# Two cross-attention layers: the head of the pipeline with one PSUM bank per score chunk, and changed queue orders

## The chip, the cores and the metric

The kernel runs on one core of a Trainium2 chip. The metric is the device time of one execution in microseconds. Three runs of the kernel before took 77.45, 77.60 and 77.77 us, median 77.6.

## The reference

Two attention layers in a row, for 8 batches of 256 rows of `x` with 128 features and 512 rows of context with 64 features. All is float32.

```
# layer 0: softmax over the 256 query rows (axis 1), then a residual and a layer norm
q = x @ Wq + bq;  k = c @ Wk + bk;  v = c @ Wv + bv            # c: (8, 512, 64)
w = softmax(einsum('bte,bme->btm', q, k) / sqrt(128), axis=1)
y = einsum('btm,bme->bte', w, v) + x
x1 = (y - mean(y)) * rsqrt(var(y) + 1e-6) * gamma + beta
# layer 1: softmax over the 512 context rows, an output projection, and a residual
Q = x1 @ Wq + bq;  K = c @ Wk + bk;  V = c @ Wv + bv
a = softmax(einsum('bqh,bkh->bqk', Q, K) / sqrt(128), axis=-1)
out = x1 + einsum('bqk,bkh->bqh', a, V) @ Wo + bo
```

## The kernel before

The work is written by hand, engine by engine, with semaphores; no scheduler orders it. Each engine runs its own list of steps strictly in order: a step at the head of a queue that waits holds up all that stands behind it. The lists are loops over `i`, and each line `if_batch(step, i - k)` puts a step for batch `i - k` into pass `i`. The offsets differ by engine: batch 2's layer 0 scores are in pass 2 on TensorE (lines 547 to 578), its maxima in pass 3 on VectorE (lines 864 to 898), its exponentials in pass 0 on ScalarE (lines 687 to 706).

For layer 0 the weights are folded first: `W0` is the product of the two projection weights, so that `g0 = W0 x` (`mm_g0`, line 373) meets the context directly. A batch's steps are then:

- ScalarE's `round_g0` takes the high part of `g0`, VectorE's `low_g0` the low part, and ScalarE's `repeat_g0` copies the high part to the upper partitions. Batch 0 alone is computed without this split (`g0_f`).
- The context, transposed, is also split: VectorE's `round_cT_h1`, ScalarE's `round_cT_hl` ("cast" below) and GpSimd's `low_cT`. For batches 6 and 7 two casting loads of GpSimd do the first two.
- `mm_s0(b, h)` (line 386) writes the scores, in four chunks of 128 context rows by 256 queries, two chunks (h) to a PSUM bank: the banks `S0`. VectorE's `max0(b, h)` (line 755) takes the maxima of two chunks in one instruction, and ScalarE's `exp0(b, h)` (line 613) the exponentials and their sums, one instruction a chunk.
- VectorE's `invert_z0` inverts the sums, GpSimd's `divide_ctx` scales the context by them, `mm_rT` (line 503) multiplies it by the exponentials into bank 4, VectorE's `copy_rT` (line 845) takes the result out, `mm_y` (line 514) applies the value weights into bank 5, and VectorE's `add_x` and `variance` and GpSimd's `invert_std` prepare the norm. `norm(b, 0)` is on VectorE, `norm(b, 1)` on ScalarE.

Layer 1 follows four to five passes later: transpose (`mm_ynT`), `mm_g1`, `mm_s1` into the banks `S1`, maxima, exponentials, transposes, products, output.

Layer 1's own weights are folded in the head too, into corners of the banks `S1`: TensorE's `prepare_products` (line 358) and `prepare_values`, VectorE's `scale_weights` (line 729, in its pass 3, behind `low_g0(3)` and ahead of `max0(2, 1)`), TensorE's `prepare_bias`, VectorE's `scale_bias` and `add_bias_rows`, ScalarE's `copy_weights` (line 595). `mm_s1` for batch 0 waits for all of them (lines 436 to 438), since it overwrites those banks.

In the kernel before, `mm_s0(b, h)` waits for `exp0(b - 1, h)`, which reads the same bank.

Of the kernel before, what the change touches and what calls it, by code (L numbers as in the profile page):

```python
# [26 lines left out]
ALU = mybir.AluOpType  # L27
# [35 lines left out]
def build(nc, xT, xr, ctxT, ctx, packA, packB, wv0, residual, out):  # L63
    es = ExitStack()
    with es:
# [88 lines left out]
        pvalues, pbias = S1[:, 0, 128:128 + E], S1[L:2 * L, 0, 128:128 + E]  # L154
        pW1, pbg0, pbq1, pbg1 = S1[:, 1, 0:R], S1[0:R, 1, 128:129], S1[:, 1, 129:130], S1[0:R, 1, 130:131]
        pwarm = S0[:, 2]


        pa_in = sem("pa_in")
# [30 lines left out]

        g0_f_ready = sem("g0_f_ready")
        g0_mm, g0_h, g0_l, g0_ready = sem("g0_mm"), sem("g0_h"), sem("g0_l"), sem("g0_ready")
        s0_mm, nmax0_ready, w0_ready = two("s0_mm"), two("nmax0_ready"), two("w0_ready")
        rz0_ready, ctxz_ready = two("rz0_ready"), two("ctxz_ready")
        rT_mm, rT_ready, y_mm = two("rT_mm"), sem("rT_ready"), sem("y_mm")
# [60 lines left out]
        def _(pool):  # L256
# [66 lines left out]
            pool.memset(cT_h1[L:R, 3:8].bitcast(F32), 1.0).then_inc(bias_rows_late, 1)  # L323
            pool.memset(cT_h1[L:R, 0:1].bitcast(F32), 1.0).then_inc(bias_rows_late, 1)
            pool.wait_ge(bias_rows_late, 2)
            for i in range(-4, B + 5):
                if_batch(divide_ctx, i, 0)
                if_batch(invert_std, i - 2)
                if_batch(divide_ctx, i, 1)
                if_batch(residual1, i - 4)  # L330
                if_batch(low_cT, i + 2)
                if i == 1:
                    pool.wait_ge(res_in, 16)
                    pool.tensor_tensor(shift_bc[:, :], res_sb[:, 1], res_sb[:, 2], ALU.add).then_inc(shift_bc_ready, 1)
                if i == 2:
                    cast_cT_h1(5)
                if i == 3:
                    cast_cT_hl(5)

        @block.tensor  # L340
        def _(pe):
# [14 lines left out]
            keep_busy(WARM[1], pwarm)  # L356

            def prepare_products():
                pe.wait_ge(pb_in, 16)
                pe.wait_ge(prep_act, 1)  # L360
                pe.wait_ge(prep_dve, 2)
                t.matmul(pbq1, pb[:, B_WQ1:B_WQ1 + E], pb[:, B_BETA:B_BETA + 1], start=True, stop=True)
                t.matmul(pW1, pb[:, B_WQT1:B_WQT1 + E], pb[:, B_WKT1:B_WKT1 + R], start=True, stop=True).then_inc(prep_mm, 1)
# [20 lines left out]
                    keep_busy(WARM[2], pwarm)  # L384

            def mm_s0(b, h):
                if b >= 1:
                    pe.wait_ge(w0_ready[h], b)
                if b < FP:
                    pe.wait_ge(g0_f_ready, b + 1)  # L390
                    pe.wait_ge(cT_in[load_of(b)], 16)
                    if b == 0:
                        pe.wait_ge(bias_rows, 1)
                    for c in range(2 * h, 2 * h + 2):
                        last = t.matmul(S0[:, c], ctxT_sb[:, b * M + c * P:b * M + (c + 1) * P], g0_f[:, :], start=True, stop=True)
                    last.then_inc(s0_mm[h], 1)
                    return
                pe.wait_ge(g0_ready, b + 1 - FP)
                if b == 1:
                    pe.wait_ge(bias_rows, 2)  # L400
                if b == 3:
                    pe.wait_ge(bias_rows_late, 2)
                pe.wait_ge(cT_ready, b + 1)
                if b < EARLY:
                    pe.wait_ge(cT_ra, b)
                    pe.wait_ge(cT_r1, b + 1)
                else:
                    pe.wait_ge(cT_hl_cast[load_of(b)], 16)
                    pe.wait_ge(cT_h1_cast[load_of(b)], 16)
                for c in range(2 * h, 2 * h + 2):  # L410
                    t.matmul(S0[:, c], cT_hl[:, b, c * P:(c + 1) * P], g0_hh[:, b % 2], start=True, stop=False)  # L411
                    last = t.matmul(S0[:, c], cT_h1[:, b, c * P:(c + 1) * P], g0_lq[:, b % 2], start=False, stop=True)  # L412
                last.then_inc(s0_mm[h], 1)

            def mm_ynT(b):
# [18 lines left out]
            def mm_s1(b, n):  # L434
                pe.wait_ge(g1_ready, b + 1)
                if b == 0:
                    pe.wait_ge(prep_act, 3)
                    pe.wait_ge(prep_dve, ADDED)
                if b < FP:
                    pe.wait_ge(cT_ready, b + 1)  # L440
# [105 lines left out]

            for i in range(-1, B + 5):
                if_batch(mm_s0, i, 0)
                if i not in (0, 1):
                    if_batch(mm_g0, i + 1)  # L550
                if i == -1:
                    mm_g0(1)
                if i < B:
                    if_batch(mm_w1T, i - 6, 0)
                if_batch(mm_s1, i - 5, 1)
                if i >= B:
                    if_batch(mm_w1T, i - 6, 0)
                if_batch(mm_ynT, i - 4)
                if i < B + 4:
                    if_batch(mm_out, i - 7)  # L560
                if_batch(mm_s1, i - 5, 0)
                if i == B + 4:
                    mm_out(5)
                if i == 2:
                    prepare_products()
                if i == 3:
                    prepare_values()
                if_batch(mm_y, i - 2)
                if_batch(mm_s0, i, 1)
                if i == 0:  # L570
                    mm_g0(2)
                if_batch(mm_g1, i - 4)
                if_batch(mm_r1T, i - 6)
                if_batch(mm_rT, i - 1, 0)
                if_batch(mm_rT, i - 1, 1)
                if_batch(mm_w1T, i - 5, 1)
                if i == 3:
                    prepare_bias()
            mm_w1T(7, 0)
# [7 lines left out]
        def _(act):  # L587
# [25 lines left out]
            def exp0(b, h):  # L613

                act.wait_ge(nmax0_ready[h], b + 1)
                if b >= 2:
                    act.wait_ge(rT_mm[h], b - 1)
                    act.wait_ge(rz0_ready[h], b - 1)
                a.activation(w0[:, b % 2, 2 * h], S0[:, 2 * h], ACT.Exp, bias=nmax0[:, b % 2, 2 * h:2 * h + 1],  # L619
                             accum_out=z0[:, b % 2, 2 * h:2 * h + 1])  # L620
                a.activation(w0[:, b % 2, 2 * h + 1], S0[:, 2 * h + 1], ACT.Exp, bias=nmax0[:, b % 2, 2 * h + 1:2 * h + 2],  # L621
                             accum_out=z0[:, b % 2, 2 * h + 1:2 * h + 2]).then_inc(w0_ready[h], 1)

            def round_g1(b):
                act.wait_ge(g1_mm, b + 1)
# [61 lines left out]
            for i in range(-3, B + 4):  # L687
                if_batch(norm, i - 2, 1)
                if i == 2:
                    copy_weights()  # L690
                if_batch(round_g0, i + 3)
                if i == -2:
                    round_cT_hl(1)
                    repeat_g0(1)
                if_batch(copy_r1T, i - 5)
                if_batch(copy_w1T, i - 4)
                if_batch(copy_ynT, i - 2)
                if_batch(exp0, i + 2, 0)
# [5 lines left out]
                if_batch(exp0, i + 2, 1)  # L704
                if 2 <= i + 4 < EARLY:
                    round_cT_hl(i + 4)
            copy_r1T_7(1)
            copy_r1T_7(0)
# [4 lines left out]
        def _(dve):  # L713
# [41 lines left out]
            def max0(b, h):  # L755
                dve.wait_ge(s0_mm[h], b + 1)
                if b >= 2:
                    dve.wait_ge(w0_ready[h], b - 1)
                v.tensor_reduce(nmax0[:, b % 2, 2 * h:2 * h + 2], S0[:, 2 * h:2 * h + 2], AX.X, ALU.max,  # L759
                                negate=True).then_inc(nmax0_ready[h], 1)  # L760

            def invert_z0(b, h):
                dve.wait_ge(w0_ready[h], b + 1)
# [99 lines left out]

            for i in range(-1, B + 6):
                if_batch(repeat_g1, i - 6)
                if_batch(variance, i - 4)
                if i == 5:
                    scale_bias()
                if_batch(copy_rT, i - 3)
                if_batch(norm, i - 5, 0)  # L870
                if_batch(invert_z1, i - 7)
                if_batch(max0, i - 1, 0)
                if_batch(copy_w1T, i - 7)
                if_batch(invert_z0, i - 2, 1)
                if_batch(max1, i - 6, 1)
                if i < B + 5:
                    if_batch(write_out, i - 8)
                if i > 1:
                    if_batch(low_g0, i)
                if i == 4:  # L880
# [3 lines left out]
                if_batch(max1, i - 6, 0)  # L884
                if i == B + 5:
                    write_out(5)
                if_batch(max0, i - 1, 1)
                if i == -1:
                    round_cT_hl(0)
                if_batch(add_x, i - 3)  # L890
                if_batch(invert_z0, i - 1, 0)
                if_batch(low_g1, i - 5)
                if i == 5:
                    add_bias_rows()
                if i < 4:
                    if_early(round_cT_h1, i + 1)
                if i == 0:
                    low_g0(1)
            copy_w1T(7)
            write_out(6)  # L900
            invert_z1(7)
# [49 lines left out]
```

## Time and profile before

| | |
|---|---|
| median of three runs | 77.6 us |
| the profiled execution | 78.09 us |
| its span, first to last instruction | 76.2 us |
| TensorE busy | 70.7 us (93%) |
| VectorE busy | 60.8 us (80%) |
| ScalarE busy | 55.7 us (73%) |
| GpSimd busy | 43.7 us (57%) |
| granted clock of TensorE | 1.000 |

PE is TensorE, PEld its weight loads, DVE VectorE, ACT ScalarE, POOL GpSimd. Times are microseconds from the start of the span. A matmul in float32 stands as two instructions. An exponential with a sum stands as an ACTIVATE and a read of the accumulator. The share of an engine over the whole span says little here, since the head, the steady passes and the tail have different limits.

### The profile page before, as it was taken

The page shows a single profiled execution, that of the slowest core. Times are in us where ns is not written, and L with a number is a line of the kernel's source. Part 1 is how long each engine was busy: PE and PEld are TensorE (multiplying, and loading weights), DVE is VectorE, ACT ScalarE, POOL GpSimd, SP SyncE. Part 2 cuts the span into 40 slices and gives each one's busy share as a digit, 9 for nine tenths or more (in the row PEclk, how much of TensorE's full clock was granted, in tenths as well). Part 3 has the DMA queues.
Part 4 walks back from the last instruction along what each step waited for, and adds up shares of the span by engine and source line. Part 5 has one row for each costly group of instructions (what it writes and reads, how often), then busy time and mean ns, then how long its engine had stood idle before and what let it go on. Part 6 is the DMA issues. An engine that isn't in the chain of part 4 may idle for free.

```text
span 76.2 us, 1721 instructions
## 1 busy us (share of the span) xinstructions
PE 70.7 (93%) x434; PEld 51.7 (68%) x434; DVE 60.8 (80%) x180; ACT 55.7 (73%) x161; POOL 43.7 (57%) x84
## 2 busy tenths in 40 slices
PE   4999789999989969999999999999999989999970
PEld 3757474978758638688569947856976758486940
DVE  4456868599988899999968995976988988797640
ACT  3316899999999967999995987475278694939420
POOL 5938339386998949967964745652830890510200
DMA  0798889999934040000000020020002020100222
GB/s 11 241 256 243 223 245 311 181 266 182 322 101 131 0 138 4 0 0 0 0 0 9 0 69 0 0 69 4 0 14 63 0 73 0 46 23 0 77 69 69
DMA packets 5943, 6.55 MB, mean 86 GB/s; under 512 B 621, under 2 KB 4526, under 8 KB 5934
## 3 DMA queue, kind: packets, MB, share of 16 engines
q1 hardware_dynamic: 5550, 5.72, 28.5%
q0 software_dynamic: 160, 0.52, 2.3%
q10 hardware_dynamic: 224, 0.20, 0.8%
q8 instruction: 4, 0.07, 0.4%
q14 instruction: 5, 0.04, 0.2%
HBM read 5.39 MB, written 1.05 MB: 85 GB/s over the span
## 4 chain that ended last, share of the span: by engine, by line
PE 66%; ACT 16%; DVE 8%; issue 6%; DVEq 0%; ACTq 0%
PE WT L459 10%; PE WT L511 10%; PE bank L477 8%; PE S L445 5%; PE S L446 5%; PE S L347 4%; PE bank L432 4%; ACT w L621 4%; ACT w L619 4%; PE bank L535 4%; ACT g_hh L611 3%; PE bank L382 3%; PE WT L523 3%; ACT cT_hl L659 3%; DVE nmax L759 3%
## 5 line engine op out<-in xcount | busy, mean ns | idle before, releaser
L511 PE MATMUL WT<-w,ctxz 128*65 128x256 f32 x64 | 15.3, 381 | 0.0
L511 PEld LDWEIGHTS WT<-w,ctxz 128*65 128x65 f32 x64 | 8.4, 137 | 5.2 <-issue 1.2
L759 DVE TENSOR_REDUCE nmax<-S 128x2 f32<-128x512 f32 x16 | 10.9, 682 | 1.0 <-PE S L412 0.8
L273 POOL TENSOR_TENSOR ctxz<-ctx_sb,rz 128x130 f32<-128x130 f32 x16 | 7.2, 449 | 7.4 <-DVE rz L766 7.2
L639 ACT ACTIVATE w<-S,nmax 128x512 f32<-128x512 f32 x16 | 11.0, 687 | 0.2 <-DVE nmax L792 0.2
L792 DVE TENSOR_REDUCE nmax<-S 128x1 f32<-128x512 f32 x16 | 10.8, 677 | 0.2 <-PE S L446 0.2
L264 POOL TENSOR_TENSOR cT_hl<-ctxT_sb,cT_h 64x512 fp32r<-64x512 f32 x8 | 10.1, 1264 | 1.6 <-DVE cT_h L843 1.6
L646 ACT ACTIVATE w1T<-WT 128x512 f32<-128x512 f32 x8 | 4.8, 597 | 8.3 <-PE WT L459 8.3
L302 POOL TENSOR_TENSOR x1b<-x1g,bias_bc 128x256 f32<-128x256 f32 x8 | 5.8, 726 | 7.8 <-DVE o_sb L815 7.5
L459 PE MATMUL WT<-ident,w 128*128 128x128 f32 x64 | 9.7, 276 | 0.0
L411 PE MATMUL S<-g_hh,cT_hl 128*128 128x256 f32 x28 | 8.7, 332 | 1.0 <-ACT w L621 0.7
L459 PEld LDWEIGHTS WT<-ident,w 128*128 128x128 f32 x64 | 7.5, 140 | 3.1 <-issue 1.8
L619 ACT ACTIVATE w<-S,nmax 128x256 f32<-128x256 f32 x16 | 7.5, 471 | 0.5 <-DVE nmax L759 0.2
L445 PE MATMUL S<-cT_hl,g_hh 128*128 128x512 f32 x16 | 7.8, 489 | 0.0
L621 ACT ACTIVATE w<-S,nmax 128x256 f32<-128x256 f32 x16 | 7.5, 470 | 0.0
L412 PE MATMUL S<-g_lq,cT_h 97*128 97x256 f32 x28 | 7.3, 282 | 0.0
L411 PEld LDWEIGHTS S<-g_hh,cT_hl 128*128 128x128 f32 x28 | 5.3, 190 | 2.3 <-ACT w L621 1.9
L477 PE MATMUL bank<-w1T,ctx_sb 128*64 128x256 f32 x48 | 6.5, 391 | 0.3 <-issue 0.3
L446 PE MATMUL S<-cT_h,g_lq 97*128 97x512 f32 x16 | 6.4, 398 | 0.0
L283 POOL TENSOR_SCALAR var_eps<-mv 128x2 f32<-128x2 f32 x8 | 1.6, 197 | 7.9 <-DVE mv L777 7.8
L805 DVE COPY w1T<-WT 128x512 f32<-128x512 f32 x8 | 5.4, 677 | 0.8 <-PE WT L459 0.8
L298 POOL TENSOR_TENSOR x1g<-yn,res_sb 128x256 f32<-128x256 f32 x8 | 5.9, 735 | 0.0
(99 smaller groups left out, 165.0 us busy)
## 6 DMA issues: line engine op xcount, KB each, us to landing
out<-o_sb SPq DMA_DIRECT2D x7, 128.0 KB, 1.8
ctx_sb<-in_ctx SPq DMA_DIRECT2D x4, 130.0 KB, 4.0
ctx_sb<-in_ctx SPq DMA_DIRECT2D x2, 260.0 KB, 8.8
xT_sb<-in_xT SPq DMA_DIRECT2D x4, 128.0 KB, 3.6
x_sb<-in_xr SPq DMA_DIRECT2D x4, 128.0 KB, 4.0
xT_sb<-in_xT SPq DMA_DIRECT2D x2, 256.0 KB, 6.8
ctxT_sb<-in_ctxT SPq DMA_DIRECT2D x2, 256.0 KB, 7.8
x_sb<-in_xr SPq DMA_DIRECT2D x2, 256.0 KB, 8.9
```

The lines of the kernel that those rows point to most:

```text
L264: pool.tensor_tensor(cT_hl[0:L, b], ctxT_sb[0:L, b * M:(b + 1) * M], cT_h1[0:L, b].bitcast(F32), ALU.subtract).then_inc(cT_ready, 1)
L411: t.matmul(S0[:, c], cT_hl[:, b, c * P:(c + 1) * P], g0_hh[:, b % 2], start=True, stop=False)
L445: t.matmul(S1[:, n], g1_hh[:, b % 2, n * P:(n + 1) * P], cT_hl[:, b], start=True, stop=False)
L446: t.matmul(S1[:, n], g1_lq[:, b % 2, n * P:(n + 1) * P], cT_h1[:, b], start=False, stop=True).then_inc(s1_mm[n], 1)
L459: last = t.transpose(WT[:, n, c], w1[:, b % 2, n, c * P:(c + 1) * P], ident[:, :])
L477: last = t.matmul((R1T_5 if b == 5 else R1T)[half], ctx_sb[:, b, c, 0:L], w1T[:, b % 2, c], start=(c < 2), stop=(c >= 2))
L511: last = t.matmul(RT, ctxz[:, b % 2, c], w0[:, b % 2, c], start=(c == 0), stop=(c == NM - 1))
L619: a.activation(w0[:, b % 2, 2 * h], S0[:, 2 * h], ACT.Exp, bias=nmax0[:, b % 2, 2 * h:2 * h + 1], accum_out=z0[:, b % 2, 2 * h:2 * h + 1])
L621: a.activation(w0[:, b % 2, 2 * h + 1], S0[:, 2 * h + 1], ACT.Exp, bias=nmax0[:, b % 2, 2 * h + 1:2 * h + 2], accum_out=z0[:, b % 2, 2 * h ...
L639: a.activation(w1[:, b % 2, n], S1[:, n], ACT.Exp, bias=nmax1[:, b % 2, n:n + 1], accum_out=z1[:, b % 2, n:n + 1]).then_inc(w1_ready[n], 1)
L759: v.tensor_reduce(nmax0[:, b % 2, 2 * h:2 * h + 2], S0[:, 2 * h:2 * h + 2], AX.X, ALU.max, negate=True).then_inc(nmax0_ready[h], 1)
L792: v.tensor_reduce(nmax1[:, b % 2, n:n + 1], S1[:, n], AX.X, ALU.max, negate=True).then_inc(nmax1_ready[n], 1)
```

## The change

Batch 0's four score chunks go to four banks (`S0A`, bank 4, `S0B`, bank 5), each with its own maximum (`max0_0`) and its own exponential (`exp0_0`). Batch 1's scores go to layer 1's banks `S1`, so `mm_s0(1, h)` no longer waits for batch 0's exponentials. `prepare_products`, which writes into one of these banks, moves to the end of its pass and waits for batch 1's exponentials. ScalarE's cast of batch 1 moves ahead of `round_g0(1)`, its cast of batch 5 and `copy_weights` move, and some steps of VectorE and GpSimd change places.

```diff
+        S0_0 = [S0A[:, 0:T], bank4[:, 0:T], S0B[:, 0:T], bank5[:, 0:T]]
+        S0_1 = [S1[:, c // 2, (c % 2) * T:(c % 2 + 1) * T] for c in range(NM)]
+        def s0_chunk(b, c):
+            return S0_0[c] if b == 0 else S0_1[c] if b == 1 else S0[:, c]
...
@@ GpSimd
-            for i in range(-4, B + 5):
+            low_cT(1)
+            low_cT(0)
+            for i in range(0, B + 5):
                 if_batch(divide_ctx, i, 0)
+                if i == 2:
+                    low_cT(4)
+                    divide_ctx(2, 1)
                 if_batch(invert_std, i - 2)
-                if_batch(divide_ctx, i, 1)
+                if i != 2:
+                    if_batch(divide_ctx, i, 1)
                 if_batch(residual1, i - 4)
-                if_batch(low_cT, i + 2)
+                if i != 2:
+                    if_batch(low_cT, i + 2)
@@ TensorE
             def prepare_products():
+                pe.wait_ge(w0_ready[1], 2)
...
             def mm_s0(b, h):
-                if b >= 1:
+                if b == 2:
+                    pe.wait_ge(w0_ready[0], 1)
+                    pe.wait_ge(w0_ready[1], 1)
+                if b >= 3:
                     pe.wait_ge(w0_ready[h], b)
...
-                    for c in range(2 * h, 2 * h + 2):
-                        last = t.matmul(S0[:, c], ctxT_sb[:, b * M + c * P:b * M + (c + 1) * P], g0_f[:, :], start=True, stop=True)
-                    last.then_inc(s0_mm[h], 1)
+                    for c, done in ((2 * h, s0_first[h]), (2 * h + 1, s0_mm[h])):
+                        t.matmul(s0_chunk(0, c), ctxT_sb[:, c * P:(c + 1) * P], g0_f[:, :], start=True, stop=True).then_inc(done, 1)
...
-                if i == 2:
-                    prepare_products()
                 if i == 3:
                     prepare_values()
                 if_batch(mm_y, i - 2)
...
                 if_batch(mm_w1T, i - 5, 1)
+                if i == 2:
+                    prepare_products()
@@ ScalarE
+            def exp0_0(c):
+                h, second = c // 2, c % 2
+                act.wait_ge((nmax0_first[h], nmax0_ready[h])[second], 1)
+                last = a.activation(w0[:, 0, c], s0_chunk(0, c), ACT.Exp, bias=nmax0[:, 0, c:c + 1], accum_out=z0[:, 0, c:c + 1])
+                if second:
+                    last.then_inc(w0_ready[h], 1)
...
                 if_batch(norm, i - 2, 1)
                 if i == 2:
+                    round_cT_hl(5)
+                if i == 3:
                     copy_weights()
+                if i == -2:
+                    round_cT_hl(1)
                 if_batch(round_g0, i + 3)
                 if i == -2:
-                    round_cT_hl(1)
+                    exp0_0(0)
                     repeat_g0(1)
+                    exp0_0(1)
+                    exp0_0(2)
+                    exp0_0(3)
...
-                if 2 <= i + 4 < EARLY:
+                if 2 <= i + 4 < EARLY - 1:
                     round_cT_hl(i + 4)
@@ VectorE
+            def max0_0(h, second):
+                c = 2 * h + second
+                dve.wait_ge((s0_first[h], s0_mm[h])[second], 1)
+                v.tensor_reduce(nmax0[:, 0, c:c + 1], s0_chunk(0, c), AX.X, ALU.max,
+                                negate=True).then_inc((nmax0_first[h], nmax0_ready[h])[second], 1)
...
                 if_batch(repeat_g1, i - 6)
+                if i > 5:
+                    if_batch(norm, i - 5, 0)
                 if_batch(variance, i - 4)
...
-                if_batch(norm, i - 5, 0)
+                if i == 5:
+                    norm(0, 0)
                 if_batch(invert_z1, i - 7)
-                if_batch(max0, i - 1, 0)
+                if i == 2:
+                    invert_z0(0, 1)
+                if i > 1:
+                    if_batch(max0, i - 1, 0)
...
+                if i == 5:
+                    add_bias_rows()
                 if i > 1:
                     if_batch(low_g0, i)
...
                 if_batch(low_g1, i - 5)
-                if i == 5:
-                    add_bias_rows()
...
                 if i == 0:
+                    max0_0(0, 0)
                     low_g0(1)
+                    max0_0(0, 1)
+                    max0_0(1, 0)
+                    max0_0(1, 1)
```

## Rows read from the trace of the kernel before

**Rows 1.** Busy time by stage; columns as its second line says.
```profile
core 0: us, PE busy (x) PEld busy (x) DVE busy (x) ACT busy (x) POOL busy (x), PEclk, DMA share, GB/s
10.00:15.00 5.00, 4.67 (x31) 3.48 (x29) 3.43 (x10) 4.85 (x16) 2.70 (x5) 1.00 1.00 253
...
28.60:70.00 41.40, 41.12 (x266) 30.02 (x268) 36.74 (x106) 31.46 (x91) 23.12 (x46) 1.00 0.06 17
```
**Rows 2.** The chain that ended last: start us, us, engine, tile, line.
```profile
28.19 0.34 DVE yn L834
...
28.58 0.44 PE bank L425 x2
```
**Rows 3.** Timeline of ScalarE: start, us, line, operation, out<-in, [idle before].
```profile
6.81 0.56 ACT L611 ACTIVATE g_hh<-bank,bg_high,high_g 97x256 fp32r<-97x256 f32 x1 [0.60 <-PE bank L382]
7.39 0.63 ACT L659 ACTIVATE cT_hl<-ctxT_sb 64x512 fp32r<-64x512 f32 x1
7.93 0.41 ACT L663 ACTIVATE g_hh<-g_hh 64x256 fp32r<-64x256 f32 x1
8.57 0.47 ACT L619 ACTIVATE w<-S,nmax 128x256 f32<-128x256 f32 x1 [0.23 <-DVE nmax L759]
...
9.93 0.48 ACT L621 ACTIVATE w<-S,nmax 128x256 f32<-128x256 f32 x1
...
10.52 0.63 ACT L659 ACTIVATE cT_hl<-ctxT_sb 64x512 fp32r<-64x512 f32 x1
...
16.82 0.47 ACT L619 ACTIVATE w<-S,nmax 128x256 f32<-128x256 f32 x1
...
22.69 0.25 ACT L597 ACTIVATE Wvo<-S 64x128 f32<-64x128 f32 x1
22.97 0.27 ACT L598 ACTIVATE Wvo<-S 64x128 f32<-64x128 f32 x1
...
26.84 0.49 ACT L654 ACTIVATE yn<-y,shift,rstd 128x128 f32<-128x128 f32 x1
```
**Rows 4.** Timeline of TensorE, in the head.
```profile
6.56 2.11 PE L395 MATMUL S<-g_f,ctxT_sb 65*128 65x256 f32 x8
...
9.64 0.38 PE L411 MATMUL S<-g_hh,cT_hl 128*128 128x256 f32 x1 [0.54 <-ACT w L621]
...
13.19 0.35 PE L411 MATMUL S<-g_hh,cT_hl 128*128 128x256 f32 x1 [0.16 <-ACT g_hh L663]
...
14.18 0.28 PE L362 MATMUL S<-pb 128*128 128x1 f32 x2
14.31 0.44 PE L363 MATMUL S<-pb 128*128 128x97 f32 x2
14.59 0.64 PE L523 MATMUL WT<-wv_sb,rT 65*128 65x128 f32 x4
...
17.09 0.47 PE L411 MATMUL S<-g_hh,cT_hl 128*128 128x256 f32 x1
...
18.48 0.71 PE L523 MATMUL WT<-wv_sb,rT 65*128 65x128 f32 x4
...
27.14 0.56 PE L445 MATMUL S<-cT_hl,g_hh 128*128 128x512 f32 x1
```
**Rows 5.** Timeline of VectorE, in the head.
```profile
7.85 0.69 DVE L759 TENSOR_REDUCE nmax<-S 128x2 f32<-128x512 f32 x1
...
15.42 0.48 DVE L747 SCALAR_TENSOR_TENSOR g_lq<-bank,bg,g_hh 97x256 fp32r<-97x256 f32 x1 [0.71 <-ACT g_hh L611]
15.82 0.15 DVE L731 TENSOR_TENSOR bq1b<-S,pb 128x1 f32<-128x1 f32 x1
...
16.11 0.68 DVE L759 TENSOR_REDUCE nmax<-S 128x2 f32<-128x512 f32 x1
16.70 0.41 DVE L786 TENSOR_TENSOR y<-WT,x_sb 128x256 f32<-128x256 f32 x1
...
18.04 0.39 DVE L849 COPY rT<-WT 65x256 f32<-65x256 f32 x1
```

More of the change, by code:

```diff
@@ L192, in build @@
         g0_mm, g0_h, g0_l, g0_ready = sem("g0_mm"), sem("g0_h"), sem("g0_l"), sem("g0_ready")
+        s0_first, nmax0_first = two("s0_first"), two("nmax0_first")
         s0_mm, nmax0_ready, w0_ready = two("s0_mm"), two("nmax0_ready"), two("w0_ready")
@@ L386, in mm_s0 @@
             def mm_s0(b, h):
-                if b >= 1:
+                if b == 2:
+                    pe.wait_ge(w0_ready[0], 1)
+                    pe.wait_ge(w0_ready[1], 1)
+                if b >= 3:
                     pe.wait_ge(w0_ready[h], b)
-                if b < FP:
+                if b == 0:
                     pe.wait_ge(g0_f_ready, b + 1)
                     pe.wait_ge(cT_in[load_of(b)], 16)
-                    if b == 0:
-                        pe.wait_ge(bias_rows, 1)
-                    for c in range(2 * h, 2 * h + 2):
-                        last = t.matmul(S0[:, c], ctxT_sb[:, b * M + c * P:b * M + (c + 1) * P], g0_f[:, :], start=True, stop=True)
-                    last.then_inc(s0_mm[h], 1)
+                    pe.wait_ge(bias_rows, 1)
+                    for c, done in ((2 * h, s0_first[h]), (2 * h + 1, s0_mm[h])):
+                        t.matmul(s0_chunk(0, c), ctxT_sb[:, c * P:(c + 1) * P], g0_f[:, :], start=True, stop=True).then_inc(done, 1)
                     return
@@ L402, in mm_s0 @@
                     pe.wait_ge(bias_rows_late, 2)
-                pe.wait_ge(cT_ready, b + 1)
+                pe.wait_ge(cT_ready, 1 if b == 1 else b + 1)
                 if b < EARLY:
@@ L410, in mm_s0 @@
                 for c in range(2 * h, 2 * h + 2):
-                    t.matmul(S0[:, c], cT_hl[:, b, c * P:(c + 1) * P], g0_hh[:, b % 2], start=True, stop=False)
-                    last = t.matmul(S0[:, c], cT_h1[:, b, c * P:(c + 1) * P], g0_lq[:, b % 2], start=False, stop=True)
+                    t.matmul(s0_chunk(b, c), cT_hl[:, b, c * P:(c + 1) * P], g0_hh[:, b % 2], start=True, stop=False)
+                    last = t.matmul(s0_chunk(b, c), cT_h1[:, b, c * P:(c + 1) * P], g0_lq[:, b % 2], start=False, stop=True)
                 last.then_inc(s0_mm[h], 1)
@@ L439, in mm_s1 @@
                 if b < FP:
-                    pe.wait_ge(cT_ready, b + 1)
+                    pe.wait_ge(cT_ready, 2)
                     pe.wait_ge(cT_r, b + 1)
@@ L618, in exp0 @@
                     act.wait_ge(rz0_ready[h], b - 1)
-                a.activation(w0[:, b % 2, 2 * h], S0[:, 2 * h], ACT.Exp, bias=nmax0[:, b % 2, 2 * h:2 * h + 1],
+                a.activation(w0[:, b % 2, 2 * h], s0_chunk(b, 2 * h), ACT.Exp, bias=nmax0[:, b % 2, 2 * h:2 * h + 1],
                              accum_out=z0[:, b % 2, 2 * h:2 * h + 1])
-                a.activation(w0[:, b % 2, 2 * h + 1], S0[:, 2 * h + 1], ACT.Exp, bias=nmax0[:, b % 2, 2 * h + 1:2 * h + 2],
+                a.activation(w0[:, b % 2, 2 * h + 1], s0_chunk(b, 2 * h + 1), ACT.Exp, bias=nmax0[:, b % 2, 2 * h + 1:2 * h + 2],
                              accum_out=z0[:, b % 2, 2 * h + 1:2 * h + 2]).then_inc(w0_ready[h], 1)
+            def exp0_0(c):
[4 more added lines that the diff above has]
+                    last.then_inc(w0_ready[h], 1)
             def round_g1(b):
@@ L697, in _ @@
                 if_batch(copy_ynT, i - 2)
-                if_batch(exp0, i + 2, 0)
+                if i > -2:
+                    if_batch(exp0, i + 2, 0)
                 if_batch(exp1, i - 3, 1)
@@ L703, in _ @@
                     if_batch(repeat_g0, i + 3)
-                if_batch(exp0, i + 2, 1)
-                if 2 <= i + 4 < EARLY:
+                if i > -2:
+                    if_batch(exp0, i + 2, 1)
+                if 2 <= i + 4 < EARLY - 1:
                     round_cT_hl(i + 4)
@@ L758, in max0 @@
                     dve.wait_ge(w0_ready[h], b - 1)
-                v.tensor_reduce(nmax0[:, b % 2, 2 * h:2 * h + 2], S0[:, 2 * h:2 * h + 2], AX.X, ALU.max,
+                scores = S1[:, h].rearrange("p (c t) -> p c t", c=2) if b == 1 else S0[:, 2 * h:2 * h + 2]
+                v.tensor_reduce(nmax0[:, b % 2, 2 * h:2 * h + 2], scores, AX.X, ALU.max,
                                 negate=True).then_inc(nmax0_ready[h], 1)
+            def max0_0(h, second):
[3 more added lines that the diff above has]
+                                negate=True).then_inc((nmax0_first[h], nmax0_ready[h])[second], 1)
             def invert_z0(b, h):
@@ L869, in _ @@
                 if_batch(copy_rT, i - 3)
-                if_batch(norm, i - 5, 0)
+                if i == 5:
+                    norm(0, 0)
                 if_batch(invert_z1, i - 7)
-                if_batch(max0, i - 1, 0)
+                if i == 2:
+                    invert_z0(0, 1)
+                if i > 1:
+                    if_batch(max0, i - 1, 0)
                 if_batch(copy_w1T, i - 7)
-                if_batch(invert_z0, i - 2, 1)
+                if i > 2:
+                    if_batch(invert_z0, i - 2, 1)
                 if_batch(max1, i - 6, 1)
@@ L886, in _ @@
                     write_out(5)
-                if_batch(max0, i - 1, 1)
+                if i > 1:
+                    if_batch(max0, i - 1, 1)
                 if i == -1:
```

## Prediction

> **What bounds the kernel now.** I read the busy time by stage first, then the chain that ended last, then the timelines of TensorE, ScalarE and VectorE up to 29 us. By stage, ScalarE is the full engine early: 4.85 of 5 us between 10 and 15, where GpSimd has 2.70; from 28.60 to 70.00 TensorE is busy 41.12 of 41.40 us [rows 1]. So the end is set by when TensorE enters that dense stretch: a microsecond won or lost before 28.6 reaches the end one to one, and nothing after it can give a loss back. The chain says which piece of work opens the stretch: VectorE's first half of layer 0's norm of batch 1 (28.19), then the transpose on TensorE at 28.58 [rows 2]. Before that the chain is mostly ScalarE's: from the exponential at 8.57 on it hardly stands still [rows 3].
>
> **The change part by part.** All starts are those of the profiled execution, whose span is 76.2 us and whose own time is 78.09, so 1.89 us lie around the span; the median of the runs is 77.6, 0.49 below it. I work out the shift on the profiled execution and put it on the median.
>
> *Four banks, maximum and exponential by chunk.* Batch 0's four products are eight instructions from 6.56 to 8.67 [rows 4]; at 0.22 each the last six take 1.32, so chunk 0 is there at 7.35 instead of both halves at about 7.8 and 8.7. A maximum over 128x256 is in no row. Its bounds are 0.15 (the operation on one element per partition at 15.82) and the 0.69 of the 128x512 one; I take 0.41, the addition over 128x256 out of PSUM at 16.70 [rows 5], and 0.34 as its step. With 0.05 and 0.03 for the hand-overs (the 512-wide maximum ended at 7.85 + 0.69 = 8.54 and its exponential began at 8.57), the first exponential starts at 7.35 + 0.05 + 0.41 + 0.03 = 7.84, against 8.57. But the repeat of batch 1's high part now stands behind it, not in the idle time before it. The queue is: exponential alone 0.59 (9.93 to 10.52), repeat 0.44 (0.41 and a hand-over), two exponentials at 0.45 (8.57 to 9.93 is three of them), the last 0.59 [rows 3]: 7.84 + 2.52 = 10.36, against 10.52. The four smaller maxima with batch 1's low part among them (0.34 x 4 + 0.40 = 1.76 from 7.40) end near 9.2, ahead of the exponentials that want them. Gain on ScalarE: 0.16. With the bounds of the maximum it is from 0.4 gained to 0.1 lost.
>
> That row says that splitting is worth 0.16 here. The Trainium skill (Perfetto Trace Analysis, Optimizing Scalar/DVE Operations) says that breaking up instructions may let work finish sooner if ScalarE and VectorE are not saturated but cause bubbles elsewhere. Read for the first exponential alone that would be the whole 0.73, and the sum below would be 0.57 lower, 78.0; the condition is not met on ScalarE (4.85 of 5), so I keep 0.16.
>
> *Cast of batch 1 moved.* 0.63 on ScalarE [rows 3] now goes ahead of batch 1's high part, into its idle 0.60 before 6.81. It costs about 0.05 there and is in the sum above.
>
> *Batch 1's scores in layer 1's banks.* They need not wait for batch 0's exponentials: the idle 0.54 before 9.64 goes [rows 4]. TensorE is then ahead by that and more, an estimated 0.5 to 1.0, but batch 2's scores wait for ScalarE's repeat, which ran right before 13.19 and comes 0.16 earlier: start 13.03. What TensorE won before it, it waits for there.
>
> *The products for layer 1 moved to the end of that pass.* This is the costly part. They were between 14.18 and 14.59 (0.41), their last result at 14.31 + 0.44 = 14.75 [rows 4]. They now stand behind the products with batch 1's weights. From 13.19 to 17.09 is 3.90, less 0.41 is 3.49: these end at 13.03 + 3.49 = 16.52, and the moved products give their result 0.57 after (14.18 to 14.75): 17.09. VectorE's queue was not changed to follow. scale_weights is still right behind the low part of batch 3 and ahead of the second maximum of batch 2. It started at 15.82 without waiting [rows 5]; it would be reached at 15.66 and now waits until 17.12. Queued behind it are: the maximum at 16.11, the addition at 16.70, the cast for batch 4, the statistics of batch 0 and the copy at 18.04, all in one queue. The maximum goes from 16.11 to 17.41, 1.30 later. ScalarE's second exponential of batch 2 (16.82) waits for it to 18.13, and with it stand about 1.5 us of idle ScalarE, since its next cast is behind that exponential; TensorE's product with the value weights (18.48) waits for the copy to about 19.8. Bounds of this term: 0, if all of it lay beside other work, and 1.45, the whole wait.
>
> *From there to 28.6.* Batch 3 and 4 repeat the round ScalarE, VectorE, TensorE with little idle, so 1.30 goes along. Two things change it. ScalarE's copy of the output weights, 22.69 to 23.24, 0.55 [rows 3], now comes one pass later, so the norm of batch 1 (26.84) is 1.30 - 0.55 later by ScalarE alone. The norm's VectorE half and the statistics make layer 1's first product g1 late by the full 1.30, and ScalarE waits about 0.3 for that: 26.84 + 0.75 + 0.3 = 27.9. The weight copy then stands behind it: 0.40 for the norm, 0.55: 28.85. Layer 1's first scores (27.14 [rows 4]) wait for this copy, as they overwrite the bank it reads; they start at about 28.95 and take 0.63. The transpose that stood at 28.58 starts at 29.55.
>
> *Other orders.* VectorE's norm now ahead of the variance, and the bias rows ahead of the low part: they take away the wait before 28.58, where the chain had VectorE [rows 2]; worth up to 27.77 (27.14 + 0.63) against 28.58, so 0.81, if ScalarE's copy were not last. Here it is last, so they count 0. GpSimd's low cast of batch 4, ahead of two steps of its queue, has 2.70 of 5 us to hide in [rows 1] and lies beside the stall. GpSimd's two casting loads stay last in their passes and are wanted by batch 6 alone, past 28.6. On the load queue of SyncE nothing moves.
>
> The sum: 29.55 - 28.58 = 0.97, and by the one to one of the dense stretch about 1.0: profiled 79.1, median 78.6. The likeliest case's own range, from the chunk maximum (0.3 either way) and from what the rounds between 18 and 28 absorb or add (0.3), is 78.1 to 79.2.
>
> **The rivals.**
>
> *Faster.* The place is between 27.1 and 28.6. If the 1.30 is taken up before that (0.55 of the weight copy, the waits of 0.54 and of the transposes), the weight copy ends before 27.1 and the early norm lets the transpose go at 27.77: 0.65 to 0.81 gained, 76.9. It decides from the weight copy being done by 27.1. For it: the chain's VectorE row at 28.19 is the only wait of TensorE worth naming there, and it goes. Against it: a ScalarE at 4.85 of 5 has nothing to absorb 1.3 with. Chance 0.17.
>
> *No change.* The stall is real but half hidden: 1.30 less 0.55 less the 0.81 of the norm, near 0, with the weight copy beside other work; 77.6, up to 78.0. For it: these three terms stand in the same queues. Against: the weight copy must still be done before layer 1's first scores. Chance 0.14.
>
> *Slower by more.* TensorE gets idle times of 0.5 to 1.0 (before 13.03), 1.5 (before 19.8) and 0.8 (before 28.95). The granted clock is 1.00 in all stretches read, past the idle 0.54 too [rows 1, 4]. If it fell to its lower level in one 5 us stretch, some 4 us of products would take twice as long, less what the idle covers: 79.5 to 82. The Trainium skill (TensorE: Matmul & The Clock Gate, Part 1) says that the clock falls from 2.4 to 1.2 GHz when the engine is not kept busy. By that rule it could; no row here shows it falling. Chance 0.07.
>
> **How the numbers follow.** The forecast has the rest, 0.62; predicted 78.6. About 0.5% (0.39 us) is what a measurement of this kernel can tell from no change. The forecast's range lies above 78.0, so slower has 0.62 + 0.07 = 0.69, the same 0.14, faster 0.17. The range takes in the forecast, the no-change case and the lower part of the last one, and leaves out the faster case: 77.3 to 79.4.
>
> **What would show it.** In the changed profile: ScalarE's first exponential near 7.84 and its cast of batch 2 near 10.4 (right) or near 9.8 (the split is worth more). VectorE idle about 1.4 us before scale_weights, with TensorE named as releaser; if that wait is under 0.5, the main step is wrong. ScalarE idle about 1.5 us before the second exponential of batch 2, and TensorE before the product with the value weights of batch 1. Layer 1's first scores released by ScalarE's weight copy, after 28.5; if they start near 27 the rival is right. After that TensorE dense, with the same length to the end as before (76.2 - 28.6 = 47.6); if that length differs by more than 0.3, the one to one is wrong.

## The result, and the profile after

The changed kernel ran four times beside the kernel before: 78.77 and 79.05 us with a granted clock of 1.00 over the whole span, and 80.64 and 80.95 us with a mean clock of 0.977, against 77.45 to 77.77 before. The ratio, 1.0156 with an interval of 1.0105 to 1.0208, is of the first two, as in the other two the clock fell for a while and a fourth execution of the kernel before, at 80.14, was slow too. 1.0156 of the 77.6 before is 78.8. So the change made the kernel slower by 1.2 us with the full clock (forecast: 1.0), and by about 3 us when the clock fell. The profile shown is of the execution of 80.95 (span 79.1).

TensorE, VectorE and ScalarE in the changed kernel, by stage (columns as in [rows 1]):
```profile
10.00:15.00 5.00, 3.90 (x23) 2.69 (x23) 3.37 (x10) 4.85 (x15) 2.57 (x5) 1.00 1.02 283
15.00:20.00 5.00, 3.65 (x23) 2.80 (x22) 2.95 (x12) 3.07 (x11) 2.91 (x5) 1.00 1.00 307
20.00:25.00 5.00, 4.79 (x20) 3.51 (x21) 3.49 (x14) 4.22 (x13) 4.00 (x10) 0.66 0.07 17
...
30.64:72.00 41.36, 40.83 (x262) 29.83 (x262) 36.52 (x104) 30.98 (x90) 23.23 (x47) 1.00 0.06 17
```
The same stretch after 15 in the kernel before:
```profile
15.00:20.00 5.00, 5.00 (x34) 4.08 (x33) 4.55 (x17) 4.83 (x16) 3.90 (x9) 1.00 1.05 229
```
ScalarE, the full engine of the head, is still at 4.85 between 10 and 15, as in [rows 1], and then falls to 3.07 of 5 us, where it had 4.83; TensorE falls from 5.00 to 3.65. Something stops both after 15. From 20 to 25 the clock is 0.66 in the mean.

VectorE's timeline of the changed kernel (start, us, engine, line, operation, tiles, idle before and its releaser) shows what stops them; the counterpart is [rows 5]:
```profile
7.50 0.42 DVE L801 TENSOR_REDUCE nmax<-S 128x1 f32<-128x256 f32 x1 [1.11 <-PE S L413]
...
15.36 0.48 DVE L781 SCALAR_TENSOR_TENSOR g_lq<-bank,bg,g_hh 97x256 fp32r<-97x256 f32 x1 [0.57 <-ACT g_hh L628]
17.54 0.16 DVE L765 TENSOR_TENSOR bq1b<-S,pb 128x1 f32<-128x1 f32 x1 [1.69 <-PE S L378]
...
17.84 0.68 DVE L794 TENSOR_REDUCE nmax<-S 128x2 f32<-128x512 f32 x1
...
19.77 0.39 DVE L891 COPY rT<-WT 65x256 f32<-65x256 f32 x1
```
scale_weights started without a wait in [rows 5]. Now it waits 1.69 for the moved products on TensorE (L378), and the maximum and the copy of rT behind it start 1.73 later than in [rows 5], at 17.84 and 19.77.

ScalarE of the changed kernel, against [rows 3]:
```profile
7.96 0.47 ACT L645 ACTIVATE w<-S,nmax 128x256 f32<-128x256 f32 x1 [0.51 <-DVE nmax L801]
...
10.47 0.63 ACT L684 ACTIVATE cT_hl<-ctxT_sb 64x512 fp32r<-64x512 f32 x1
...
12.62 0.41 ACT L688 ACTIVATE g_hh<-g_hh 64x256 fp32r<-64x256 f32 x1
...
18.55 0.47 ACT L636 ACTIVATE w<-S,nmax 128x256 f32<-128x256 f32 x1 [1.88 <-DVE nmax L794]
```
The first exponential is 0.61 earlier, the cast of batch 2 only 0.05; then the second exponential of batch 2 waits 1.88 for VectorE's maximum.

TensorE of the changed kernel, against [rows 4]:
```profile
13.28 0.36 PE L428 MATMUL S<-g_hh,cT_hl 128*128 128x256 f32 x1 [0.96 <-DVE cT_h L885]
...
17.06 0.44 PE L378 MATMUL S<-pb 128*128 128x97 f32 x2
...
20.21 0.71 PE L540 MATMUL WT<-wv_sb,rT 65*128 65x128 f32 x4 [1.55 <-DVE rT L891]
20.68 0.43 PE L428 MATMUL S<-g_hh,cT_hl 128*128 128x256 f32 x1
20.91 0.42 PE L429 MATMUL S<-g_lq,cT_h 97*128 97x256 f32 x1
21.12 0.42 PE L428 MATMUL S<-g_hh,cT_hl 128*128 128x256 f32 x1
21.34 0.41 PE L429 MATMUL S<-g_lq,cT_h 97*128 97x256 f32 x1
21.55 3.22 PE L528 MATMUL WT<-w,ctxz 128*65 128x256 f32 x8
...
30.64 0.47 PE L462 MATMUL S<-cT_hl,g_hh 128*128 128x512 f32 x1 [0.38 <-issue]
...
31.19 0.39 PE L442 MATMUL bank<-ident,yn 128*128 128x128 f32 x2
```
The value product of batch 1 waits 1.55, the third engine on which the same wait appears. After it the score products stand 0.21 to 0.23 apart, where they stood 0.12 to 0.19 apart in the kernel before (18.95 to 19.50), and the eight products behind them take 3.22 us, 1.89 there. The granted clock by the microsecond in the same trace (columns as in [rows 1]):
```profile
19.00:20.00 1.00, 0.00 (x0) 0.00 (x0) 1.00 (x6) 0.98 (x5) 1.00 (x2) 1.00 0.78 292
20.00:21.00 1.00, 0.79 (x6) 0.79 (x7) 0.97 (x4) 0.97 (x3) 0.82 (x2) 0.91 0.01 4
21.00:22.00 1.00, 1.00 (x6) 0.81 (x6) 0.86 (x3) 0.97 (x5) 0.84 (x4) 0.50 0.07 16
...
24.00:25.00 1.00, 1.00 (x7) 0.76 (x6) 0.10 (x2) 0.57 (x1) 0.81 (x4) 0.88 0.26 57
```
0.50 is 1.2 GHz. The engine had stood idle for 1.55 us and was busy without a gap while the clock was low. That costs 3.22 - 1.89 = 1.33 on the eight products and about 0.3 on the four before them, 1.6 together, most of the 1.9 that lie between the means of the two pairs of times (80.80 and 78.91).

### The profile page after: what moved, and what is told of

It reads as the page before. It is cut to its first block, busy times and chain, and to the rows that moved or that the text cites. A ratio compares the mean times of both kernels' runs of the same rounds, so it can differ in the third digit from the quotient of the medians.

```text
span 79.1 us, 1724 instructions
## 1 busy us (share of the span) xinstructions
PE 72.0 (91%) x434; PEld 52.6 (67%) x434; DVE 60.4 (76%) x182; ACT 55.8 (71%) x161; POOL 43.3 (55%) x84
## 4 chain that ended last, share of the span: by engine, by line
PE 70%; DVE 15%; ACT 6%; issue 5%; DVEq 0%; ACTq 0%
PE WT L528 15%; PE WT L476 7%; PE bank L494 5%; PE S L462 5%; PE WT L540 4%; PE bank L397 4%; PE S L361 4%; PE S L463 4%; PE S L428 3%; PE bank L449 3%; PE S L429 3%; PE bank L552 3%; DVE nmax L834 3%; ACT w L645 3%; PE bank L442 2%
## 5 line engine op out<-in xcount | busy, mean ns | idle before, releaser
L528 PE MATMUL WT<-w,ctxz 128*65 128x256 f32 x64 | 16.6, 407 | 0.1
L528 PEld LDWEIGHTS WT<-w,ctxz 128*65 128x65 f32 x64 | 9.1, 148 | 6.2 <-issue 2.3
L794 DVE TENSOR_REDUCE nmax<-S 128x2 f32<-128x512 f32 x14 | 9.6, 683 | 1.1 <-PE S L429 0.9
L636 ACT ACTIVATE w<-S,nmax 128x256 f32<-128x256 f32 x14 | 6.6, 471 | 2.3 <-DVE nmax L794 2.2
L638 ACT ACTIVATE w<-S,nmax 128x256 f32<-128x256 f32 x14 | 6.6, 470 | 0.0
L540 PE MATMUL WT<-wv_sb,rT 65*128 65x128 f32 x32 | 5.0, 277 | 1.6 <-DVE rT L891 1.6
L540 PEld LDWEIGHTS WT<-wv_sb,rT 65*128 65x128 f32 x32 | 4.7, 191 | 2.3 <-DVE rT L891 1.7
```

The source lines that it names most:

```text
L528: last = t.matmul(RT, ctxz[:, b % 2, c], w0[:, b % 2, c], start=(c == 0), stop=(c == NM - 1))
L540: last = t.matmul(Y[:, n], rT[:, b % 2, n * P:(n + 1) * P], wv0_sb[:, :], start=True, stop=True)
L794: v.tensor_reduce(nmax0[:, b % 2, 2 * h:2 * h + 2], scores, AX.X, ALU.max, negate=True).then_inc(nmax0_ready[h], 1)
```

## The experiments

Theories at the start: (A) the moved products hold VectorE's queue at scale_weights, and that alone is the loss; (B) the loss is elsewhere in the change (banks, casts, the weight copy a pass later). Later ones are named where they come up. The moment at which the inputs land moves the head by up to 0.9 us from execution to execution (layer 0's first product is copied at 4.86 to 5.77 in the traces), so traces of different kernels are compared by differences within each.

**The changed kernel again.** No edit.

> The changed kernel once more, for a profile with the clock at its upper level and for how often the clock falls. Theory T (VectorE's queue stands behind scale_weights, and that delay is carried to the end): 78.8 to 79.0 with the clock at 1.00, with layer 1's first scores at 28.9 to 29.3 us of the span. Rival U (the loss comes with the falling clock alone): with the clock at 1.00 throughout no slower than 78.0.

80.1 to 80.78 in four executions, ratio 1.0343 (1.0278 to 1.0408), each with a mean clock of 0.976 to 0.978, so this ratio is of the fallen clock and not to be set beside 1.0156. No execution kept the full clock, so T and U were not told apart here; the runs below do that. With the first four, the clock fell in 6 of 8.

**scale_weights follows the products.** VectorE's queue alone is changed:
```diff
+                if i == 4:
+                    scale_weights()
                 if i > 1:
                     if_batch(low_g0, i)
...
-                if i == 3:
-                    scale_weights()
```

> The changed kernel with scale_weights moved on VectorE from pass 3 (ahead of max0(2, 1)) to pass 4 (ahead of low_g0(4)); all else as changed. Theory T: the wait of 1.7 us on VectorE goes, 77.2 to 77.7, 1.2 to 1.6 below the changed kernel, and the idle 1.5 us of TensorE before the second value product goes. Rival U (the loss comes from copy_weights, which now comes a pass later and holds up layer 1's first scores): stays at 78.4 or above.

77.46, ratio 0.9952 (0.9919 to 0.9984). scale_weights starts at 18.52 without a wait, and TensorE has none of over 0.24 us between 13 and 34. One step moved in one queue gives back the whole loss and turns the change into a gain.

**The products back.** In TensorE's loop, in the changed kernel:
```diff
+                if i == 2:
+                    prepare_products()
                 if i == 3:
                     prepare_values()
...
-                if i == 2:
-                    prepare_products()
```

> The changed kernel with prepare_products put back to its old place on TensorE, ahead of mm_y(0) in pass 2, still behind its wait for batch 1's exponentials. Theory T: the same gain by the other end of the same wait, 77.2 to 77.8; TensorE waits under 0.2 us at the products. Rival V (the move was needed, since TensorE would stand at the products for batch 1's exponentials): 78.3 or above, with a TensorE wait of 0.5 us or more at that line.

77.2, ratio 0.9913 (0.9872 to 0.9954). The other end of the same wait, and the same verdict; TensorE does not stand at the products for batch 1's exponentials, so V falls and the move was not needed. VectorE's timeline of this kernel, scale_weights without a wait:
```profile
14.82 0.48 DVE L781 SCALAR_TENSOR_TENSOR g_lq<-bank,bg,g_hh 97x256 fp32r<-97x256 f32 x1 [0.57 <-ACT g_hh L628]
15.22 0.15 DVE L765 TENSOR_TENSOR bq1b<-S,pb 128x1 f32<-128x1 f32 x1
```
The gain did not arrive whole: from batch 2's scores to batch 1's transpose the trace has 14.51 us (before: 28.58 - 13.19 = 15.39, 0.88 more), but from those scores to the end it has 62.57, only 0.44 less than the 63.01 before. TensorE now waits further on:
```profile
32.87 0.63 PE L476 MATMUL WT<-ident,w 128*128 128x128 f32 x4 [0.24 <-DVE rT L891]
```

**The products late, nothing else.** The kernel before, with that one move:
```diff
-                if i == 2:
-                    prepare_products()
                 if i == 3:
                     prepare_values()
...
+                if i == 2:
+                    prepare_products()
                 if i == 3:
                     prepare_bias()
```

> The kernel before with only prepare_products moved to the end of its pass 2. Theory T: this one move makes the kernel before 1.0 to 1.6 us slower (78.6 to 79.2), with VectorE waiting about 1.4 us at scale_weights. Rival U: it costs under 0.4 us (77.2 to 78.0), since ScalarE and TensorE take the delay up before layer 1 starts.

79.08 to 79.11 in four executions with the full clock (0.996 to 1.00), ratio 1.0159 (1.0100 to 1.0218): the loss of the whole change, from this one move. The clock fell in the other two, 80.73 and 80.88. VectorE's timeline of this kernel:
```profile
16.81 0.16 DVE L731 TENSOR_TENSOR bq1b<-S,pb 128x1 f32<-128x1 f32 x1 [1.56 <-PE S L363]
```
and TensorE's:
```profile
19.48 0.71 PE L523 MATMUL WT<-wv_sb,rT 65*128 65x128 f32 x4 [1.54 <-DVE rT L849]
...
29.59 0.44 PE L425 MATMUL bank<-ident,yn 128*128 128x128 f32 x2 [0.64 <-DVE yn L834]
```
From the transpose to the end: 77.2 - 29.59 = 47.61, against 76.2 - 28.58 = 47.62 before. A loss ahead of that transpose reaches the end one to one. With theory A shown from three sides, B falls as the cause of the loss.

**The idle time filled.** Ten extra products of zeros, whose result nobody reads, in the idle time before the value product of the changed kernel:
```diff
                 if i == 3:
                     prepare_values()
+                    pe.wait_ge(prep_dve, 4)
+                    keep_busy(10, S1[:, 1, 256:512])
```

> The changed kernel with ten products of zeros on TensorE behind prepare_values in pass 3, where it stands idle for 1.5 us; they write into a part of the bank S1 that nothing reads then. Theory C (the idle time of TensorE before the second value product is what lets its clock fall from 20 us on): clock at 1.00 in nearly all executions, 78.6 to 79.1, so 1.5 below the executions with the fallen clock, although work is added. Rival D (the clock falls for a reason outside that stretch): as often at 0.978 and 80.1 or more as the changed kernel.

78.65 to 79.31 in six executions, clock 0.997 to 1.00 in all, ratio 1.0149 (1.0117 to 1.0182). TensorE of this kernel:
```profile
17.81 1.26 PE L361 MATMUL S<-warm 128*128 128x256 bf16 x10
...
19.53 0.71 PE L540 MATMUL WT<-wv_sb,rT 65*128 65x128 f32 x4 [0.46 <-DVE rT L893]
...
20.55 1.89 PE L528 MATMUL WT<-w,ctxz 128*65 128x256 f32 x8
...
28.32 0.47 PE L462 MATMUL S<-cT_hl,g_hh 128*128 128x512 f32 x1
```
The stall is as long as before (VectorE waits 1.70 at scale_weights), but the eight products take 1.89 again. So the fall of the clock was a second cost behind the same idle time, and with the clock held the change loses the same 1.2. The stall takes more than that from the changed kernel: undone, it gives 1.6 to 1.9 (1.0156 against 0.9952 and 0.9913), as it also hid what the rest of the change gains.

**And the weight copy a pass earlier.** On ScalarE, on top of the last one, against my step that this copy holds layer 1's first scores:
```diff
                 if i == 2:
-                    round_cT_hl(5)
-                if i == 3:
                     copy_weights()
+                    round_cT_hl(5)
```

> e4 with copy_weights put back into ScalarE's pass 2, ahead of the cast of batch 5. My prediction's step (layer 1's first scores wait for the weight copy, which came a pass later): 0.4 to 0.6 below e4, 78.1 to 78.5, with these scores starting near 28.4. Rival (ScalarE or VectorE holds them up as long anyway): within 0.15 of e4.

79.21, ratio 1.0188 (1.0154 to 1.0223): no gain, as the rival had it. With batch 2's scores at 12.62 and 12.60, layer 1's first scores start at 28.01 instead of 28.32, batch 1's transpose at 28.66 instead of 28.86, but GpSimd's low cast for batch 6 starts at 31.61 instead of 31.59, and TensorE's transposes for batch 0's second weights at 34.48 instead of 34.46. The copy was last by no more than 0.3; right behind it stood something else. That this lay in VectorE's queue or GpSimd's is not shown.

**The norm early for batch 1 alone**, in the kernel before, as the change has it for that batch:
```diff
                 if_batch(repeat_g1, i - 6)
+                if i == 6:
+                    norm(1, 0)
                 if_batch(variance, i - 4)
...
-                if_batch(norm, i - 5, 0)
+                if i != 6:
+                    if_batch(norm, i - 5, 0)
```

> The kernel before with one move alone: VectorE's norm of batch 1 ahead of the variance of batch 2. The prediction's step (the wait of TensorE before 28.58 goes, up to 0.81, and reaches the end one to one): 76.7 to 77.0 and the transpose near 27.8. Rival (VectorE and GpSimd are full behind it and take part of it back): 77.1 to 77.4, with new waits of TensorE between 31 and 38 us.

78.29, ratio 1.0058 (1.0026 to 1.0090): slower, which neither theory had, though the transpose that the chain named as the opener of the dense stretch [rows 2] starts 0.92 earlier, at 27.66 (0.77 counted from batch 2's scores, 13.04 here). The gain is taken back on TensorE at batch 6's scores:
```profile
32.98 0.36 PE L411 MATMUL S<-g_hh,cT_hl 128*128 128x256 f32 x1 [0.55 <-ACT g_hh L663]
```
ScalarE's repeat, the releaser named, was over at 31.95 + 0.42 = 32.37. What ended last is on GpSimd, in the same trace:
```profile
28.12 0.19 POOL L283 TENSOR_SCALAR var_eps<-mv 128x2 f32<-128x2 f32 x1 [1.24 <-DVE mv L777]
...
30.82 0.73 POOL L302 TENSOR_TENSOR x1b<-x1g,bias_bc 128x256 f32<-128x256 f32 x1
31.50 1.26 POOL L264 TENSOR_TENSOR cT_hl<-ctxT_sb,cT_h 64x512 fp32r<-64x512 f32 x1
```
The norm ahead of the variance makes VectorE's mean and variance later; GpSimd waits 1.24 for them (0.99 in the kernel before), and its low cast of batch 6 stands behind that and ends at 32.76.

**The low cast of batch 6 first.** The last one, and on GpSimd:
```diff
-                if_batch(residual1, i - 4)
+                if i != 4:
+                    if_batch(residual1, i - 4)
                 if_batch(low_cT, i + 2)
+                if i == 4:
+                    residual1(0)
```

> e7 (the kernel before with the norm of batch 1 early) with one more move: GpSimd's low_cT(6) ahead of residual1(0) in its pass 4. In e7 TensorE had its transpose 0.9 us earlier and stood 0.55 us before batch 6's scores at 32.98, where low_cT(6) ended at 32.76. Theory G (GpSimd's queue took the gain back): that wait falls under 0.2, as ScalarE's repeat was done at 32.37, and the time is 0.3 to 0.5 below e7, 77.7 to 78.0 beside it and 0 to 0.4 below the kernel before. Rival H (VectorE, full from 24 to 39 us, holds the rest anyway): within 0.15 of e7, the wait moves to the next value product or transpose.

77.87, ratio 1.0008 (0.9987 to 1.0029): 0.4 back, so GpSimd was what held batch 6. But no gain: TensorE now waits for VectorE at the next place.
```profile
33.72 0.63 PE L462 MATMUL WT<-ident,w 128*128 128x128 f32 x4 [0.44 <-DVE rT L852]
```

**The products back and the norm early for batch 1 alone**, in the changed kernel: the products as above, and in VectorE's loop the norm of all other batches behind the copy of rT again.
```diff
-                if i > 5:
-                    if_batch(norm, i - 5, 0)
+                if i == 6:
+                    norm(1, 0)
...
-                if i == 5:
-                    norm(0, 0)
+                if i != 6:
+                    if_batch(norm, i - 5, 0)
```

> The kernel with prepare_products put back (e2), and VectorE's norm ahead of the variance for batch 1 alone, as the kernel before has it from batch 2 on. In e2 TensorE waits 0.24 us for copy_rT at 32.9, since from batch 2 on the norm now stands ahead of that copy. Theory N (the early norm is worth its place once, and costs in every later pass): 76.8 to 77.1, 0.2 to 0.4 below e2. Rival M: the same as e2 within 0.15, as TensorE has other waits there.

77.16, ratio 0.9909 (0.9876 to 0.9942): the wait for the copy of rT goes, the time stays, as rival M had it. GpSimd's low cast (30.43 + 1.27 = 31.70) and ScalarE's repeat (31.66) end right ahead of batch 6's scores at 31.91.

**The best one.** The last kernel with the low cast of batch 6 first, as above.

> e5 (changed kernel, products back, norm early once) with low_cT(6) ahead of residual1(0). In e5 the low cast ended at 31.70 and ScalarE's repeat at 31.66, both just ahead of batch 6's scores, so Theory G gives little: 0 to 0.15 below e5, 77.0 to 77.2, since ScalarE's chain stands there at the same time. It is also to tell what the four banks and layer 1's banks are worth in the head, by its distance to e8: by the prediction's step 0.16.

76.91, ratio 0.9875 (0.9844 to 0.9905), better than both kernels. With the same two edits the kernel before stood at 1.0008, so the rest of the change is worth about 1.0 once the products are back, where 0.16 was expected. The intervals of this kernel and the last (0.9909) overlap, so that step is not clear of noise. TensorE of this kernel has no wait at the place of the 0.44:
```profile
32.10 0.36 PE L431 MATMUL S<-g_hh,cT_hl 128*128 128x256 f32 x1
...
33.29 0.63 PE L479 MATMUL WT<-ident,w 128*128 128x128 f32 x4
```

**Where the 1.0 is: VectorE's bias rows, done alone and undone alone.** First into the kernel that stood at 1.0008:
```diff
+                if i == 5:
+                    add_bias_rows()
                 if i > 1:
                     if_batch(low_g0, i)
...
                 if_batch(low_g1, i - 5)
-                if i == 5:
-                    add_bias_rows()
```

> The kernel before with layer 1's norm of batch 1 early, batch 6's low cast ahead of the residual (as in the run before), and one more part of the change: VectorE's two bias rows (0.29 each) stand ahead of the low part of batch 5, where VectorE waits 0.49 for ScalarE at 23.60, and no longer in its full queue at 25.76. Theory V (from 25 on VectorE is the full engine, and the wait of 0.44 at 33.72 for the copy of rT is what is left of its queue): 0.65 leaves the full stretch, 0.49 of it falls into the wait, so the copy of rT comes about 0.5 earlier, the 0.44 goes, and the time falls to about 77.4 (ratio 0.993 to 0.996). Rival W (the 0.96 between this kernel and the best one lies in the head, in the four banks and the moved casts): the wait at 33.72 changes little and the time stays at 77.8 to 77.9 (ratio 0.999 to 1.002).

77.37, ratio 0.9955 (0.9927 to 0.9983): 0.5% gained, as theory V had it. ScalarE's high part right ahead of the rows starts at 23.05, and at 23.01 in the kernel that stood at 1.0008, so the starts behind it can be compared; batch 2's scores, at 12.58 and 12.93, would be a worse mark, as the 0.35 between them is gone by then without any edit. The two rows now lie where VectorE waited 0.49:
```profile
23.24 0.29 DVE L744 TENSOR_TENSOR bias_bc<-S,shift_bc 64x128 f32<-64x128 f32 x1
23.56 0.30 DVE L745 TENSOR_TENSOR bias_bc<-S,shift_bc 64x128 f32<-64x128 f32 x1
23.89 0.48 DVE L750 SCALAR_TENSOR_TENSOR g_lq<-bank,bg,g_hh 97x256 fp32r<-97x256 f32 x1
```
The copy of rT ahead of the transposes comes 0.40 earlier (32.77 instead of 33.17). One part of V was wrong: the wait for it stays, 0.47. Batch 6's scores came earlier too (31.69 instead of 32.13), so queue and waiter moved together. Then the reverse edit, in the best kernel.

> The best kernel so far (76.9) with the two bias rows of VectorE back behind the low part of layer 1's first product, the one edit undone. Theory V: VectorE's queue is 0.5 to 0.6 later from 25.8 on, the transposes at 33.29 wait for the copy of rT again, and the time rises by 0.4 to 0.6, to about 77.4 (ratio about 0.993 to 0.996). Rival W: the rows have room there and the time stays at 76.9 to 77.0 (ratio 0.987 to 0.989).

77.34, ratio 0.9966 (0.9932 to 1.0000): 0.4 lost by the medians, 0.7 by the ratios (0.9875 before the edit), and the wait is there again.
```profile
33.11 0.63 PE L479 MATMUL WT<-ident,w 128*128 128x128 f32 x4 [0.47 <-DVE rT L894]
```
So 0.4 to 0.7 of the 1.0 is the bias rows' place, 0.4 done alone (1.0008 to 0.9955) and 0.4 to 0.7 undone alone. The other 0.3 to 0.6 was not taken apart: banks, casts, the weight copy's pass and GpSimd's order for batch 4 are left in it.

## Why the prediction was right, and where not

- **The stall at scale_weights** (forecast 1.45 on VectorE): right in mechanism, place and order, measured 1.69 with TensorE as releaser; ScalarE 1.88 for the 1.5 forecast, TensorE 1.55 for the 1.5 before 19.8, at 20.21. The moved products gave their result at about 17.5, not 17.09: they started at 16.92 for my 16.52, 0.25 of it because batch 2's scores started at 13.28 for 13.03.
- **The split**: the first exponential was 7.96 for 7.84, since chunk 0's maximum started at 7.50 for 7.40; its duration (0.42 for 0.41) and the queue behind it (10.47 - 7.96 = 2.51 for 2.52) were right. So the term of 0.16 was 0.05, and batch 2's scores turned even that into a loss of 0.09: they started 0.25 after the repeat's end (12.62 + 0.41) where it was 0.10 before (12.68 + 0.41 = 13.09, 13.19). The row names VectorE's cast as releaser, but that is batch 3's, for which these scores do not wait; why the 0.10 became 0.25 is not shown. The Trainium skill (Perfetto Trace Analysis, Optimizing Scalar/DVE Operations) ties the gain of breaking up instructions to engines that aren't saturated but cause bubbles elsewhere; the trace agrees, 0.61 at the first exponential and 0.05 behind a ScalarE at 4.85 of 5.
- **The weight copy as what holds layer 1's first scores, and the transpose by it**: this step failed. With the copy a pass earlier the scores moved by 0.31, the transpose by 0.20 and the time not at all. The sum came out near because the shift that it passed on was there in VectorE's queue as well: with the products moved alone, and no later weight copy, the loss is the same 1.0159. (28.95 + 0.63 is 29.58, not 29.55; the sum is 1.0 either way.)
- **One to one**: right for the stall by itself (47.61 against 47.62 from the transpose to the end, products moved alone), wrong as a rule. In the changed kernel that length is 79.1 - 31.19 = 47.91, and 76.9 - 28.86 = 48.04 with the idle time filled, so 0.3 to 0.4 of the loss arose behind the transpose, which the sum had at nothing; TensorE's idle time in the dense stretch went from 0.28 (41.40 - 41.12, [rows 1]) to 0.53 (41.36 - 40.83). That the sum came within 0.2 is in part luck. Of the 0.77 gained up to the transpose by the early norm alone nothing reached the end (from batch 2's scores to the end 76.4 - 13.04 = 63.36, before 63.01), as VectorE, GpSimd's low cast and batch 6's scores follow close behind. "Nothing after it can give a loss back" held in these runs; that a gain would arrive was never shown by the 41.12 of 41.40 in [rows 1].
- **The other orders at 0**: right in this kernel, as the whole change loses what the products moved alone lose (1.0156 and 1.0159, each to about 0.005), but the reason was wrong. The early norm was not worth up to 0.81: alone it cost 0.4. The bias rows, which I had put with it, were worth 0.4 to 0.7 without the stall.
- **The rivals.** Faster and no change fell with the stall. The one with the fallen clock, at 0.07, came true in 6 of 8 executions: 80.1 to 80.95, inside its 79.5 to 82 and outside the range. Its idle time (1.5) and its price were near; its chance was too low, since I read the 1.00 past a 0.54 idle in [rows 4] as evidence for an idle three times as long.

## What to carry to other kernels

When a step moves in one engine's queue, walk the queue of whoever waits for its result: 0.4 us of products moved behind later work cost 1.2 us in the kernel before, because the waiter stood ahead of the maximum and the copy that two other engines wanted. In the changed kernel, moving the waiter as well gave back the whole loss. Before pricing a gain at the piece of work that opens a full stretch, look for what is second and third there on the other engines; the chain shows only the last. A releaser that the trace names but that had ended long before the wait did (32.37 for a start at 32.98) is not the one: look for the work that ended last.

## What the chip showed that was not expected

TensorE's clock fell to 1.2 GHz soon after an idle time of 1.55 us in the middle of dense work, when the engine was already busy again, in 8 of 14 executions of the two kernels that had it (the change, and the products moved alone). It stayed low for about three microseconds, at a price of about 1.7 us (means of 80.6 against 78.9 for the change, 80.8 against 79.1 for the products moved alone); with the idle time cut to 0.46 by products of zeros it fell in none of 12. The Trainium skill (TensorE: Matmul & The Clock Gate, Part 1) says that the clock falls from 2.4 to 1.2 GHz when the engine is not kept busy; the 8 executions agree. In the other 6 it did not fall: in the profile of the products moved alone, the granted clock stayed at 1.00 past an idle time of 1.54. Why the same idle time lets the clock fall in one execution and not in the next was not explained.
